# Last probability tiles transposed into score banks, gate one block later, first-half norms shared with ScalarE

## The diff under test

The probabilities of tiles 62 and 63 are transposed into score banks S0 and S3 instead of the T banks, without a wait for a T bank. The input products of two expert blocks, not one, stand ahead of the last value mix (`EARLY`), and the transpose of the first half's gate weights stands two mix steps earlier (`weightsT0`). The second half's gate (its exponentials and VectorE steps) stands one expert block later. The first half's norms now go as the second half's did: ACT centres the projection (`centre`, step 49) and applies the second norm (`norm_second`, step 54), DVE makes the shifts.

```diff
--- before.py
+++ after.py
@@ -68,16 +68,16 @@
 
 AT = dict(rows=(2, 10, 22, 25), rows_out=(2, 11, 23, 26), late=14, late_out=15, values=17, values_out=18,
           out_bias=20, out_bias_out=21, mix=4,
-          sums=37, spread=40, attn_out=44, attn=45, project=47, norms=48, normedT=56, normedT_out=56, low=57,
+          sums=37, spread=40, attn_out=44, attn=45, project=47, norms=48, centre=49, norm_second=54, normedT=56, normedT_out=56, low=57,
           logits=58, logit_max=59, gate_exp=60, gate=61, single=51)
 
-BY = dict(spread=4, weightsT0=7, divide=1, project=2, norms=2, rstd1=3, rstd2=5, normedT=8, normedT_out=8, low=8,
-          logits=9, logit_max=8, gate_exp=9, gate=9, weightsT=17,
+BY = dict(spread=4, weightsT0=5, divide=1, project=2, norms=2, rstd1=3, rstd2=5, normedT=8, normedT_out=8, low=8,
+          logits=9, logit_max=8, gate_exp=10, gate=10, weightsT=17,
           output=20, rstd3=22, centre=4, norm_second=7)
 NORM_STEPS = {2: 4, 3: 2, 4: 2, 5: 2}
-GATE_ALSO = {9: 3, 10: 2, 11: 1, 12: 1, 13: 1, 14: 2}
+GATE_ALSO = {10: 3, 11: 2, 12: 1, 13: 1, 14: 1, 15: 2}
 GATE_STEPS = {t: 1 for t in range(61, TILES + LAG)}
-EARLY = 1
+EARLY = 2
 ALSO_ACT = (47, 49, 59)
 PIECES = 6
 WARM = (3, 5, 1, 1, 2, 5)
@@ -367,6 +367,10 @@
 
             return max((n for n in range(m) if buffer(n) == buffer(m)), default=None)
 
+        def probsT_bank(t):
+
+            return T[t % NTB] if t < TILES - 2 else (S[0] if t % 2 == 0 else S[3])
+
         def half(n):
             return slice(n * HN, (n + 1) * HN)
 
@@ -735,7 +739,7 @@
                     dve.wait_ge(s_pv, g - 1)
                 dve.wait_ge(s_et, t + 1)
                 V.tensor_copy(probsT[:, g % 2, :, at:at + QT],
-                              T[t % NTB][:, :].rearrange("p (n i) -> p n i", i=QT)).then_inc(s_tv, 1)
+                              probsT_bank(t)[:, :].rearrange("p (n i) -> p n i", i=QT)).then_inc(s_tv, 1)
 
 
             def reciprocals(n):
@@ -762,18 +766,11 @@
                 at, src = blocks(n), tokens(Y[:, HN:])
                 dve.wait_ge(s_wo, n + 1)
                 yield from statistics(1, src, at)
-                if n == 0:
-                    yield from residual(1, x1, normed, src, x_in, at, n + 1)
-                    yield from statistics(2, x1[:, at, :], at)
-                    yield
-                    yield
-                    apply(2, normed, x1[:, at, :], at, n + 1).then_inc(s_xn2, 1)
-                    return
                 V.tensor_scalar(shift[:, 0, :], stats[1][:, 0, at], -1.0, None, ALU.mult).then_inc(s_mean, 1)
                 yield
                 yield
-                dve.wait_ge(s_centred, 1)
-                dve.wait_ge(s_rstd[1], 2)
+                dve.wait_ge(s_centred, n + 1)
+                dve.wait_ge(s_rstd[1], n + 1)
                 for t in range(HT):
                     col = at.start + t
                     last = V.scalar_tensor_tensor(x1[:, col, :], normed[:, t, :], stats[1][:, 3, col:col + 1],
@@ -781,7 +778,7 @@
                 yield from then(last)
                 yield from statistics(2, x1[:, at, :], at)
                 yield
-                dve.wait_ge(s_rstd[2], 2)
+                dve.wait_ge(s_rstd[2], n + 1)
                 V.scalar_tensor_tensor(shift[:, 1, :], stats[2][:, 0, at], -1.0, stats[2][:, 3, at], ALU.mult,
                                        ALU.mult).then_inc(s_shift, 1)
 
@@ -1017,7 +1014,7 @@
                 if g >= 2:
                     act.wait_ge(s_pv, g - 1)
                 act.wait_ge(s_et, t + 1)
-                A.activation(probsT[:, g % 2, :, at:at + QT], T[t % NTB][:, :].rearrange("p (n i) -> p n i", i=QT),
+                A.activation(probsT[:, g % 2, :, at:at + QT], probsT_bank(t)[:, :].rearrange("p (n i) -> p n i", i=QT),
                              ACT.Copy).then_inc(s_ta, 1)
 
             def take_attention(n):
@@ -1026,20 +1023,21 @@
                     act.wait_ge(s_at, n)
                 A.activation(attn_raw, O[:, half(n)], ACT.Copy).then_inc(s_ao, 1)
 
-            def centre_second():
-
-                act.wait_ge(s_mean, 1)
+            def centre(n):
+
+                act.wait_ge(s_mean, n + 1)
                 for t in range(HT):
                     last = A.activation(normed[:, t, :], Y[:, HN + t * P:HN + (t + 1) * P], ACT.Identity,
                                         bias=shift[:, 0, t:t + 1])
                 last.then_inc(s_centred, 1)
 
-            def norm_second():
-
-                act.wait_ge(s_shift, 1)
+            def norm_second(n):
+
+                act.wait_ge(s_shift, n + 1)
                 for t in range(HT):
-                    last = A.activation(normed[:, t, :], x1[:, HT + t, :], ACT.Identity, bias=shift[:, 1, t:t + 1],
-                                        scale=stats[2][:, 3, HT + t:HT + t + 1])
+                    col = n * HT + t
+                    last = A.activation(normed[:, t, :], x1[:, col, :], ACT.Identity, bias=shift[:, 1, t:t + 1],
+                                        scale=stats[2][:, 3, col:col + 1])
                 last.then_inc(s_xn2, 1)
 
             def take_second(n):
@@ -1091,6 +1089,10 @@
                     act.wait_ge(s_mask, N_MASK)
                     A.activation(v_pad[:, :, :].rearrange("p n (a b) -> p n a b", a=HG)[:, :, :, 0:DK],
                                  Y[:, :].rearrange("p (n a d) -> p n a d", a=HG, d=DK), ACT.Copy).then_inc(s_v, 1)
+                if t == AT["centre"]:
+                    centre(0)
+                if t == AT["norm_second"]:
+                    norm_second(0)
                 if t == AT["normedT_out"]:
                     take_second(0)
                 if t == AT["gate_exp"]:
@@ -1104,9 +1106,9 @@
                 if m == BY["weightsT"]:
                     weightsT(1)
                 if m == BY["centre"]:
-                    centre_second()
+                    centre(1)
                 if m == BY["norm_second"]:
-                    norm_second()
+                    norm_second(1)
                 if m == BY["normedT_out"]:
                     take_second(1)
                 if m == BY["gate_exp"]:
@@ -1258,12 +1260,12 @@
 
             def transpose_probs(t):
                 pe.wait_ge(s_e, t + 1)
-                if t >= NTB:
+                if t >= NTB and t < TILES - 2:
                     act = on_act(t - NTB)
                     pe.wait_ge(s_ta if act else s_tv, moved(t - NTB, act))
                 if t == 1:
                     pe.wait_ge(s_kf, 1)
-                transpose_tokens(T[t % NTB], probs[:, t % NE, :].rearrange("p (j n) -> p j n", j=NT), NT) \
+                transpose_tokens(probsT_bank(t), probs[:, t % NE, :].rearrange("p (j n) -> p j n", j=NT), NT) \
                     .then_inc(s_et, 1)
 
             def mix_values(g, step):
```

## The computation

```python
x = x + layernorm(attention(layernorm(x)))      # 16 heads of 8, with a table of relative positions
x = x + layernorm(moe(layernorm(x)))
# attention: softmax((Q K^T + Q rel^T) / sqrt(8)) V, then Wo and bo
# moe: scores = softmax(xf @ gw + gb) over 32 experts in 8 groups; the best 4 groups by the
#      sum of their top 2; the best 4 experts in them; their scores are the weights
#      y = sum_e w_e * ((silu(xf@w1_e+b1_e) * (xf@w3_e+b3_e)) @ w2_e + b2_e) + shared expert
```

## The kernel as it stood

| what | value |
|---|---|
| time, median of 3 runs | 154.75 us (154.59 to 173.98) |
| profiled execution, its own time | 154.62 us |
| its span, slowest core | 152.9 us (151.8 to 152.9 over the cores) |
| PE busy | 142.8 us, 93% of the span |
| DVE busy | 117.2 us, 77% |
| ACT busy | 98.3 us, 64% |
| POOL busy | 63.9 us, 42% |
| chain that ended last | PE 60%, issue 15%, ACT 12%, DVE 6%, POOL 4% |

### Profiler output for the unedited kernel

One profiled execution on the slowest core, in us unless ns is written; L12 is line 12 of the kernel. 1 busy time (PEld: TensorE's weight loads), 2 busy tenths in 40 slices (PEclk: granted clock), 3 DMA queues, 4 the chain that ended last, 5 costly groups with the idle time before them and its releaser, 6 DMA issues.

```text
span 152.9 us, 4545 instructions; the slowest of 8 cores (151.8 to 152.9 us)
## 1 busy us (share of the span) xinstructions
PE 142.8 (93%) x1762; PEld 112.4 (74%) x1762; DVE 117.2 (77%) x316; ACT 98.3 (64%) x246; POOL 63.9 (42%) x88
## 2 busy tenths in 40 slices
PE   5999899999999999999999999699999999999970
PEld 4876365766567877878767677588999799999960
DVE  2778899787975877775899896747996897797663
ACT  3348699777677877855989979715579535333310
POOL 6289489799999995399011000020110000010001
PEclk9999999999999999999999999999999999999995
DMA  3001123004599006600000000000000000001001
GB/s 90 16 10 50 56 84 93 11 0 152 137 194 280 4 11 153 136 0 4 2 4 0 0 4 2 4 4 0 0 4 2 0 0 6 0 0 39 0 0 34
DMA packets 7039, 6.07 MB, mean 40 GB/s; under 512 B 739, under 2 KB 6378, under 8 KB 7018
## 3 DMA queue, kind: packets, MB, share of 16 engines
q1 hardware_dynamic: 6640, 5.64, 14.4%
q10 hardware_dynamic: 378, 0.14, 0.4%
HBM read 5.01 MB, written 0.77 MB: 38 GB/s over the span
## 4 chain that ended last, share of the span: by engine, by line
PE 60%; issue 15%; ACT 12%; DVE 6%; POOL 4%; POOLq 1%; DVEq 0%; ACTq 0%
PE T L1121 11%; PE O L1282 10%; ACT probs L1012 8%; PE S L1255 7%; PE S L1246 6%; PE T L1359 4%; PE S L1329 3%; PE S L1331 2%; PE S L1330 2%; POOL qp L514 2%; PE T L1137 2%; DVE neg_max L730 2%; PE Y L1130 1%; PE Y L1214 1%; ACT probsT L1020 1%
## 5 line engine op out<-in xcount | busy, mean ns | idle before, releaser
L730 DVE TENSOR_REDUCE neg_max<-S 128x1 f32<-128x512 f32 x64 | 41.0, 684 | 12.5 <-PE S L1255 11.9
L1012 ACT ACTIVATE probs<-S,neg_max 128x512 f32<-128x512 f32 x64 | 43.6, 693 | 2.8 <-DVE neg_max L730 2.7
L1121 PE MATMUL T<-ident,probs 128*128 128x128 f32 x256 | 33.6, 273 | 1.3 <-ACT probsT L1020 1.3
L1121 PEld LDWEIGHTS T<-ident,probs 128*128 128x128 f32 x256 | 28.6, 141 | 2.5 <-ACT probs L1012 1.5
L1020 ACT ACTIVATE probsT<-T 128x512 f32<-128x512 f32 x35 | 20.8, 605 | 13.9 <-PE T L1121 13.7
L485 POOL TENSOR_TENSOR stats<-stats,mhalf 128x2 f32<-128x2 f32 (+1 forms) x7 | 5.2, 746 | 57.8 <-DVE stats L619 57.8
L1075 ACT ACTIVATE act<-S,late_cols 128x256 f32<-128x256 f32 x30 | 14.3, 475 | 16.9 <-PE S L1331 16.0
L1246 PE MATMUL S<-k_stack,qc 96*32 96x512 f16 (+11 forms) x320 | 20.1, 340 | 1.0 <-ACT k_stack L1003 0.4
L737 DVE COPY probsT<-T 128x512 f32<-128x512 f32 x29 | 19.8, 681 | 0.9 <-PE T L1121 0.9
L1255 PE MATMUL S<-toep,qp 128*128 128x264 f16 (+23 forms) x128 | 18.5, 267 | 0.0
L864 DVE SCALAR_TENSOR_TENSOR h_sb<-S,late_cols,act 128x256 f32<-128x256 f32 x30 | 14.5, 484 | 5.2 <-PE O L1359 3.8
(11 more groups left out here) (214 smaller groups left out, 221.4 us busy)
## 6 DMA issues: line engine op xcount, KB each, us to landing
toep<-embedding_lines_dram SPq DMA_DIRECT2D x2, 192.0 KB
k_stack<-splits_dram SPq DMA_DIRECT2D x3, 128.0 KB, 2.5
q_stack<-splits_dram SPq DMA_DIRECT2D x3, 96.0 KB, 2.2
x_in<-in_L_attn_x SPq DMA_DIRECT2D x1, 256.0 KB, 3.4
splits_dram<-h_sb SPq DMA_DIRECT2D x1, 256.0 KB, 2.1
out_dram<-xn SPq DMA_DIRECT2D x2, 128.0 KB, 1.8
splits_dram<-act SPq DMA_DIRECT2D x1, 192.0 KB, 2.6
w<-in_L_ffn_sw SPq DMA_DIRECT2D x2, 64.0 KB, 2.6
```

The costliest lines, as they stand in the source:

```text
L730: V.tensor_reduce(neg_max[:, t:t + 1], S[t % NS][:, :], AX, ALU.max, negate=True).then_inc(s_m, 1)
L1012: A.activation(probs[:, t % NE, :], S[t % NS][:, :], ACT.Exp, bias=neg_max[:, t:t + 1], accum_out=sums[:, t:t + 1]).then_inc(s_e, 1)
L1121: last = pe.transpose(bank[:, t * P:(t + 1) * P], src[:, t, :], ident[:, :])
```

## Timing with the edit

Slower: a run takes 0.74% more time than it did.

The changed kernel takes 155.67 us (median of 6 runs), the kernel before 154.67 us beside it: ratio 1.0074, 95% interval 1.006 to 1.0088, about 1 us slower. Times are medians, and ratios use the fast executions alone, because in some executions the cores of one die show a lower granted clock and take longer; so a ratio can differ by about 0.1% from the quotient of the medians. The profiled execution took 155.74 us.

A forecast was written before the change was run, and what follows sets the result against it. TensorE was taken to bound the kernel where the change acts, ScalarE close behind. Terms of -1.1, +1.1 and +0.2 us left the time near 154.9 us; the prediction was 154.8 us, between 153.5 and 156.0.

The forecast's parts named there:

- The banks: End of attention loop: tiles 62 and 63 transposed without T-bank wait, about 1.1 us saved; new wait after loop 0.2 to 0.3.
- The norms in the loop: First half's norm steps on ScalarE, 84 to 88 us: logits and TensorE's later loop work come 1.0 to 1.2 us later.
- The gate: Second half's gate one expert block later: still ends before its transpose, with no cost in the sum.
- a way to the slow side: ScalarE's backlog delays T banks and late gate holds up second transpose, each up to 0.8 us: time ends at 156.4 us.
- The late gate: Slow-side case, second half: the later gate holds up the second transpose by up to 0.8 us.
- The backlog at the T banks: Slow-side case, attention loop: ScalarE's backlog also delays the T banks from step 56 on, by up to 0.8 us.
- The likeliest case: Whole kernel: gains and costs nearly cancel, time 154.8 us; chance of staying within 2% given as 0.94.
- The other two terms: Banks at the loop's end, -1.1 us with +0.2 us back after it; norms on ScalarE in the loop, +1.1 us.

## Afterwards

### Why the forecast held in size and missed its main cause

**What decided the outcome.** The kernel became 1.00 us slower (155.67 against 154.67 us, ratio 1.0074). Three parts act on three stretches and add up: the score banks with the earlier expert block save 0.8 us, ScalarE's share of the first half's norms costs 0.9 us and eats that, and the second half's gate one expert block later costs another 0.9 us, which is the net loss. With only the gate put back, the changed kernel runs at 1.0006 of the time before; with only the gate moved, the kernel before becomes 0.6% slower (155.65 against 154.81 us).

**The banks: right in mechanism, a little too large.** The transposes of tiles 62 and 63 had waited for a T bank. I forecast 1.1 us less wait there and 0.2 us back in front of the projection, 0.9 net. The 1.30 us wait went, 0.26 us of it returned inside the transposes because tile 63's exponentials were not done, and 0.22 us stood ahead of the projection. Net 0.77 us in the stretch, 0.67 us in the time (153.95 against 154.62 us) when this part, with the early expert block and the earlier transpose of the gate weights, was made alone; what each of the three gives was not measured.

**The norms in the loop: right in direction, a little too large.** I forecast 1.0 to 1.2 us, since ScalarE had no free time in the stretch from 84 to 88 us. TensorE's logits came 0.9 us later relative to step 50, and that delay was still there at tile 60. Made alone, this part took 155.65 us against 154.81 (0.84 us). What I had too much is the first of the two pieces, the centring: ScalarE did it ahead of 84 us, where it had time to spare (it had idled 0.16 us ahead of step 50's exponentials, for one), and was only 0.07 us late at tile 52 (82.58 us instead of 82.51). The second piece, 0.96 us long, fell into the full stretch and made nearly all of the delay. VectorE was busy 0.8 us less (116.4 instead of 117.2), which brought nothing.

**The gate: wrong.** The step that failed is the sentence that the second gate one block later still ends before its transpose, and with it that the move is free. VectorE's gate weights ended at 124.87 us before and their transpose began at 125.64 us, which looked like room enough for steps that shift by one block. But the start of the gate moved too, and by more than a block. ScalarE's two table loads with the exponentials between them keep the experts' activations away for 3.37 us. Before, they started right behind an activation after which ScalarE would have idled 1.21 us anyway, as the trace of the changed kernel shows: TensorE's products of the logits stand there, ahead of the next block. That gap and the blocks that TensorE was ahead covered all but 0.3 us. One block later ScalarE idled those 1.21 us first and started the loads 1.79 us later, in a gap of only 0.74 us (ScalarE's idle time at that place when the gate stood two blocks later). TensorE then waited 0.79 us for a bank instead of 0.32, and the 0.47 us more are the difference of the two gaps. VectorE, which stands behind ScalarE, came back to the experts' products at 120.69 instead of 118.90. In those 1.79 us it had done one block's two products, 0.9 us, so it was 0.9 us late with everything, up to the weights of the second half: their transpose waited 0.3 us and the first product that uses them started 0.9 us late.

With VectorE's last gate steps drawn together in the changed kernel, so that the weights were ready for their transpose, the wait there went but one of 0.4 us came at the next product (155.77 us, no gain). VectorE's amount of work from the stall to there sets the time, not its order. With the gate alone two blocks later instead of one, the stretch up to the second half's weights grew by 2.2 us (156.86 us in all against 154.62), not by the 1.2 to 1.3 us that I had worked out from VectorE's work alone, because the way of the weights through TensorE and ScalarE, hidden until then, was now waited for as well (0.93 us).

**The range.** I gave 154.8 us, from 153.5 to 156.0. The measured 155.67 us lies inside only because I had named a way to the slow side with both a longer ScalarE backlog and a late gate, each up to 0.8 us. The late gate came (0.9 us). The backlog at the T banks did not: from the logits to the transposes of tiles 60 and 61 TensorE had no further wait. The likeliest case had neither: it was 0.9 us low, which is the gate. The other two terms missed by 0.13 us (banks) and 0.1 to 0.3 us (norms) in opposite ways, so that their errors nearly cancelled, which is luck.

### What to carry to other kernels

A piece of work that blocks an in-order engine (here two table loads around a few small exponentials) is cheapest where that engine would wait longest for its next input anyway. Here one such place had 1.21 us and the next, one block later, only 0.74 us. Before moving it, follow all engines that are fed by it up to the next point that collects their results, and count how much each has left to do until there. And when several small moves are made together, time each alone: here one of three was a gain of 0.4% and the other two hid it.

### What the runs showed of the hardware that I had not expected

A table load of ScalarE took 1.28 us in every trace, and the change of table cost little beside it: before, the experts' activation ended at 115.02 us and the load began at 115.04; the load ended at 116.32 and the next activation began at 116.33. The Trainium skill, ScalarE: Activation LUTs, section "What ACT_TABLE_LOAD costs", has the load at about 1283 ns, with which this agrees, and a drain of about 1380 ns with each switch, some 2.66 us in all. Two such switches would be an estimated 5.3 us from that page; here two loads with all of the gate's exponentials took 3.37 us (115.02 to 118.39 us), so the measurement decides, and no drain of that length was paid.

The parts of the change were additive to an unusual degree: with each part alone, the stretches that it does not touch kept their lengths within 0.02 us.
